# Block operand sums per batch inside attention, and a new order of the last batches, in a gated cross-attention and FFN kernel

## The diff under test

The sums `T1` to `T4` of a batch of the second half are rounded and split in two parts (T1 to T3, then T4), each signalled apart, and those of batch 4 start inside batch 7's attention; the low parts lie in another order in memory. Batch 4's normalising and transposition, batch 5's, and the output product of batch 6 come earlier, and the early weight products (`filler`) take other places between attention's steps. The scale table is loaded and reduced at the start; two later weight blocks are scaled by ScalarE (ahead of that by GpSimd), the first stage block during batch 7. `w2` gets four buffers for three, the high part of the hidden values three for two, and in the last pair the second low part comes after the last sums. Some more waits appear in attention's last steps. Some buffers of attention have new places.

```diff
-            def t_high(n):
+            def t_high(n, first, last):
                 i = n - HT
                 act.wait_ge(diff_ok, 3 * i + 3)
-                act.activation(xH26[:, T1:T4 + 1, :, i * P:(i + 1) * P], Tf[:], ACT.Copy).then_inc(tH_ok, 1)
+                act.activation(xH26[:, first:last + 1, :, i * P:(i + 1) * P], Tf[:, first:last + 1],
+                               ACT.Copy).then_inc(tH_ok, (first == T1) + (last == T4))
...
+            def scale_filler(i):
+                act.wait_ge(fill_in[i], 16)
+                for k in range(2 * KB):
+                    w = F[FW_OF[i]][:, k * P:(k + 1) * P]
+                    a = act.activation(w, w, ACT.Copy, scale=nsc[:, i * 4 * KB + k:i * 4 * KB + k + 1])
+                a.then_inc(filler_scaled, 1)
...
             def h_high(j):
                 p, f = j // 2, j % 2
-                need(act, y_used, j - 1)
-                act.activation(hH[:, j % 2, :], hf[p][:, f, :, :].rearrange("p h n -> p (h n)"), ACT.Copy).then_inc(hH_ok, 1)
+                need(act, y_used, j - 2)
+                act.activation(hH[:, j % 3, :], hf[p][:, f, :, :].rearrange("p h n -> p (h n)"), ACT.Copy).then_inc(hH_ok, 1)
...
             shift(1)
+            relative_scales()
             weights_high(wq_in, Q0, QH, wqH_ok_dve)
...
                 results_21(p)
                 piece(p, 2)
-                if p == FPAIRS - 1:
-                    w2_low(1)
-                    h_low(1)
                 results_12(p)
             piece(FPAIRS - 1, 3)
-            for j in range(2, NCH):
+            for j in range(1, NCH):
                 w2_low(j)
                 h_low(j)
...
             pe.wait_ge(PH_ok, 56)
+            pe.wait_ge(E_ok, 56)
             scores_t(7, 1)
-            filler(0, 0, 1)
+            pe.wait_ge(x2n_ok, 5)
+            pe.wait_ge(mrows, 9)
+            turn4(W2, x2n).then_inc(x2T_ps, 1)
+            pe.wait_ge(E_ok, 57)
+            scores_t(7, 2)
             pe.wait_ge(pL_ok, 55)
             pe.wait_ge(on_ok, 27)
             values(6, 6)
-            pe.wait_ge(E_ok, 57)
-            scores_t(7, 2)
...
+            pe.wait_ge(x2n_ok, 6)
+            pe.wait_ge(b22L_ok, 1)
+            turn4(W2, x2n).then_inc(x2T_ps, 1)
             pe.wait_ge(pL_ok, 63)
             pe.wait_ge(on_ok, 31)
             values(7, 6)
             pe.wait_ge(pL_ok, 64)
             values(7, 7)
-            filler(2, 0, 1)
-            filler(2, 1, 0)
+            pe.wait_ge(h_ok, 1)
+            filler(1, 1, 0)
             pe.wait_ge(on_ok, 32)
             turn4(W1, ON).then_inc(aT_ps, 1)
-            pe.wait_ge(x2n_ok, 5)
-            turn4(W2, x2n).then_inc(x2T_ps, 1)
-            filler(2, 1, 1)
+            pe.wait_ge(E_ok, 64)
+            filler(2, 1, 0)
             pe.wait_ge(aTL_ok, 8)
```

More of the change, by code:

```diff
@@ L50 @@
 NFILL = 5
+NW2 = 4
 NEARLY = 5
@@ L68 @@
 A11, A12, N22, S1, S2, S3, S4 = range(7)
-B22, T1, T2, T3, T4 = range(5)
+T1, T2, T3, T4, B22 = range(5)
+LOW = (2, 3, 4, 1, 0)
 FW_OF = (0, 1, 2, 0, 2)
-FILL_G1, FILL_G, FILL_U1, FILL_U = (1, 5, 6, 13, 17), (2, 10, 7, 15, 19), (3, 11, 8, 14, 18), (4, 12, 9, 16, 20)
-SNAP_G, SNAP_U = (1, 3, 4, 7, 9), (2, 6, 5, 8, 10)
+FILL_G1, FILL_G, FILL_U1, FILL_U = (1, 5, 6, 14, 17), (3, 12, 9, 16, 19), (2, 7, 8, 13, 18), (4, 10, 11, 15, 20)
+SNAP_G, SNAP_U = (1, 3, 4, 8, 9), (2, 5, 6, 7, 10)
 H_FILL = (0, 2, 1, 3, 4)
@@ L226, in build @@
         stage_in = [sem(f"stage_in{c}") for c in range(2)]
-        w2_in = [sem(f"w2_in{c}") for c in range(3)]
+        w2_in = [sem(f"w2_in{c}") for c in range(NW2)]
         x_back = [sem(f"x_back{h}") for h in range(HALVES)]
@@ L507, in _ @@
             sp.wait_ge(p3_ps, 2 * (FPAIRS - 1))
-            for j in range(3):
+            for j in range(NW2):
                 sp.dma_start(w2f[:, j, :], w2[j]).then_inc(w2_in[j], 16)
@@ L512, in _ @@
                 sp.dma_start(residual_home[:, h * HT * DM:(h + 1) * HT * DM], xscr[h]).then_inc(x_back[h], 16)
-            for j in range(3, NCH):
-                sp.wait_ge(y_used, j - 2)
-                sp.dma_start(w2f[:, j % 3, :], w2[j]).then_inc(w2_in[j % 3], 16)
+            for j in range(NW2, NCH):
+                sp.wait_ge(y_used, j - NW2 + 1)
+                sp.dma_start(w2f[:, j % NW2, :], w2[j]).then_inc(w2_in[j % NW2], 16)
             for t in range(0, NBATCH, 2):
@@ L793, in _ @@
             pool.wait_ge(pv_ps, 51)
+            pool.wait_ge(E_ok, 55)
             weight_low(6)
             pool.wait_ge(PH_ok, 56)
+            pool.wait_ge(pL_ok, 52)
+            pool.wait_ge(pv_ps, 52)
+            pool.wait_ge(E_ok, 56)
             weight_low(7)
-            add_out_bias(5)
             scale_filler(2)
             pool.wait_ge(E_ok, 57)
+            pool.wait_ge(pL_ok, 53)
+            pool.wait_ge(pv_ps, 53)
             weight_low(0)
             pool.wait_ge(E_ok, 58)
+            pool.wait_ge(pL_ok, 54)
+            pool.wait_ge(pv_ps, 54)
+            pool.wait_ge(PH_ok, 58)
             weight_low(1)
             pool.wait_ge(PH_ok, 59)
+            pool.wait_ge(pL_ok, 55)
+            pool.wait_ge(E_ok, 59)
+            pool.wait_ge(pv_ps, 55)
             weight_low(2)
+            pool.wait_ge(PH_ok, 60)
             pool.wait_ge(E_ok, 60)
+            pool.wait_ge(pv_ps, 56)
+            pool.wait_ge(pL_ok, 56)
             weight_low(3)
             pool.wait_ge(E_ok, 61)
+            pool.wait_ge(pL_ok, 57)
+            pool.wait_ge(pv_ps, 57)
             weight_low(4)
+            add_out_bias(6)
+            pool.wait_ge(ve2_ok, 6)
+            root2(5)
             pool.wait_ge(PH_ok, 62)
+            pool.wait_ge(E_ok, 62)
             weight_low(5)
@@ L1268, in _ @@
             exp_full(6)
-            exp_half(6)
+            act.wait_ge(st_ps, 56)
+            exp_half(7)
             act.wait_ge(st_ps, 56)
             exp_full(7)
-            exp_half(7)
+            act.wait_ge(st_ps, 57)
+            exp_half(0)
+            act.wait_ge(nb2_ok, 5)
+            normalise2(4)
+            act.wait_ge(pL_ok, 53)
+            exp_full(0)
             act.wait_ge(qh_out, 64)
@@ L1275, in _ @@
             filler_snap(0, 0)
-            act.wait_ge(st_ps, 57)
-            exp_half(0)
+            act.wait_ge(st_ps, 58)
+            act.wait_ge(pL_ok, 54)
+            exp_full(1)
             act.wait_ge(st_ps, 58)
             exp_half(1)
-            exp_full(0)
-            exp_full(1)
+            act.wait_ge(st_ps, 59)
+            exp_half(2)
+            act.wait_ge(st_ps, 59)
+            act.wait_ge(pL_ok, 55)
+            exp_full(2)
+            filler_snap(0, 1)
+            act.wait_ge(st_ps, 60)
+            exp_full(3)
+            act.wait_ge(aT_ps, 7)
+            o_high(W1)
+            act.wait_ge(st_ps, 60)
+            exp_half(3)
+            b22_high(4, W2)
+            act.wait_ge(st_ps, 61)
+            exp_half(4)
+            t_high(4, T1, T3)
+            act.wait_ge(pL_ok, 57)
+            exp_full(4)
+            filler_high(2)
             act.wait_ge(sc_ok, HM_READY)
             filler_tanh(0)
[L1284 to L1296, removed]
+            act.wait_ge(st_ps, 62)
+            exp_half(5)
             act.wait_ge(st_ps, 62)
             exp_full(5)
-            exp_half(5)
+            scale_stage(0, 0)
             act.wait_ge(st_ps, 63)
@@ L1324, in _ @@
             filler_snap(1, 1)
-            t_high(5)
-            b22_high(6, W1)
+            scale_filler(3)
+            t_high(5, T1, T4)
+            b22_high(5, W2)
+            filler_snap(2, 1)
+            filler_tanh(2)
+            filler_high(3)
+            sums_high(0)
+            t_high(6, T1, T4)
             act.wait_ge(nb2_ok, 8)
             normalise2(7)
[L1329 to L1333, removed]
             act.wait_ge(pv_ps, 64)
@@ L1336, in _ @@
             blocks_high(0)
-            filler_tanh(3)
[L1338 to L1344, removed]
+            b22_high(6, W0)
+            filler_tanh(1)
+            scale_filler(4)
+            filler_snap(3, 1)
+            filler_high(4)
+            filler_snap(3, 0)
+            scale_stage(1, 0)
+            t_high(7, T1, T4)
+            filler_snap(4, 0)
+            filler_tanh(3)
+            b22_high(7, W1)
             filler_snap(4, 1)
             scale_stage(1, 1)
-            act.wait_ge(tL_ok, HT)
+            filler_tanh(4)
+            act.wait_ge(tL_ok, 2 * HT)
             for p in range(FPAIRS):
@@ L1506, in b22_low @@
                 dve.wait_ge(b22H_ok, i + 1)
-                dve.tensor_tensor(xL26[:, B22, :, at], bank[:, TWO:2 * TWO].rearrange("p (k n) -> p k n", k=2),
+                dve.tensor_tensor(xL26[:, LOW[B22], :, at], bank[:, TWO:2 * TWO].rearrange("p (k n) -> p k n", k=2),
                                   r32(xH26[:, B22, :, at]), ALU.subtract).then_inc(b22L_ok, 1)
@@ L2031, in _ @@
             dve.wait_ge(o_ps, 5)
-            residual(4, W1)
             dve.wait_ge(x2H_ok, 3)
             x2_low(2, W2)
```

(111 more changed lines are left out.)

173 lines of the change are left out of this document (82 added, 91 removed).

## The computation

```python
x = x + tanh(g_xattn[0]) * xattn(layernorm(x), ctx, ctx, Wq, bq, Wk, bk, Wv, bv, Wo, bo)
x = x + tanh(g_ffn[0]) * ffn(layernorm(x), w1, w1_scale, w3, w3_scale, w2, w2_scale)
# x: (8, 128, 512), 32 query heads and 8 key heads of 16; softmax over 128 keys
# ffn: y = (silu(x @ w1.T) * (x @ w3.T)) @ w2.T, 512 -> 1792 -> 512
# each 128x128 block of a weight has a scale of its own
```

## The kernel as it stood

| | |
|---|---|
| median of 3 runs | 406.48 us (405.43 to 410.04) |
| the profiled execution | 404.99 us, span 403.3 us |
| TensorE matmul busy | 358.1 us (89%) |
| VectorE, ScalarE, GpSimd busy | 261.8, 220.4, 220.8 us |
| granted clock, mean | 0.949 |
| chain that ended last | TensorE 66%, VectorE 9%, ScalarE 8%, DMA 7% |

### One profiled run, no edit

One profiled execution on the slowest core, in us unless ns is written; L12 is line 12 of the kernel. 1 busy time (PEld: TensorE's weight loads), 2 busy tenths in 40 slices (PEclk: granted clock), 3 DMA queues, 4 the chain that ended last, 5 costly groups with the idle time before them and its releaser, 6 DMA issues.

```text
span 403.3 us, 5799 instructions
## 1 busy us (share of the span) xinstructions
PE 358.1 (89%) x2128; PEld 290.5 (72%) x2128; DVE 261.8 (65%) x460; ACT 220.4 (55%) x427; POOL 220.8 (55%) x188
## 2 busy tenths in 40 slices
PE   8979996899998989445489999999999899999976
PEld 6769785787776767334368888887888678888855
DVE  2867789799998676832636787775666943333334
ACT  2661797479899864446377657767223223223210
POOL 7602797399979987203928977979911012222200
PEclk9998999799999999858599999999999999999989
DMA  7989686344560430402202113300034011122204
GB/s 263 339 274 219 201 186 199 80 93 137 122 185 5 137 137 2 156 20 85 104 2 105 55 50 105 104 2 0 1 111 177 0 54 39 39 54 52 52 28 182
DMA packets 17916, 41.89 MB, mean 104 GB/s; under 512 B 2432, under 2 KB 7552, under 8 KB 15680
## 3 DMA queue, kind: packets, MB, share of 16 engines
q1 hardware_dynamic: 17312, 40.47, 33.5%
q10 hardware_dynamic: 576, 1.05, 0.7%
HBM read 30.76 MB, written 9.44 MB: 100 GB/s over the span
## 4 chain that ended last, share of the span: by engine, by line
PE 66%; DVE 9%; ACT 8%; DMA 7%; POOL 4%; SPq 3%; issue 2%; DVEq 0%; ACTq 0%
PE ps L2179 20%; PE ps L2180 19%; PE ps L2181 19%; PE ps L2236 2%; PE ps L2225 2%; POOL PL L560 2%; DMA qscr<-QTL 2%; ACT PH L900 1%; ACT E L897 1%; PE ps L2187 1%; DMA X<-in_x 1%; DVE xL L1514 1%; DMA kscr<-KTL 1%; SPq L289 1%; DMA Kst<-kscr 1%
## 5 line engine op out<-in xcount | busy, mean ns | idle before, releaser
L560 POOL TENSOR_TENSOR PL<-E,PH 128x512 f16<-128x512 f32 x64 | 74.9, 1192 | 13.8 <-ACT PH L900 10.0
L2179 PE MATMUL ps<-xH,WH 128*128 128x512 f32 x156 | 61.7, 395 | 0.0
L2181 PE MATMUL ps<-xH,WL 128*128 128x512 f32 x156 | 61.6, 395 | 0.0
L2180 PE MATMUL ps<-xL,WH 128*128 128x512 f32 x156 | 61.5, 395 | 0.0
L607 POOL TENSOR_TENSOR w2L_f<-w2L_f,gsc 128x512 f32<-128x512 f32 x14 | 14.5, 1044 | 76.6 <-DMA w2L_f<-in_w 76.6
L2179 PE MATMUL ps<-w2H,hH 128*128 128x512 f32 x112 | 44.6, 398 | 4.3 <-DVE h L1608 2.4
L2180 PE MATMUL ps<-w2L,hH 128*128 128x512 f32 x112 | 44.2, 395 | 0.0
L2181 PE MATMUL ps<-w2H,h 128*128 128x512 f32 x112 | 44.1, 394 | 0.0
L897 ACT ACTIVATE E<-ps 128x512 f32<-128x512 f32 x64 | 37.5, 603 | 11.5 <-PE ps L2236 11.4
L1445 DVE TENSOR_REDUCE MX<-ps 128x8 f32<-128x1024 f32 x32 | 39.0, 1220 | 7.0 <-PE ps L2225 6.7
L924 ACT ACTIVATE TA<-ps,hm 128x512 f32<-128x512 f32 x28 | 19.0, 680 | 37.8 <-DVE ps L1589 17.2
(11 more groups left out here) (148 smaller groups left out, 881.3 us busy)
## 6 DMA issues: line engine op xcount, KB each, us to landing
X<-in_w SPq DMA_DIRECT2D x7, 1024.0 KB, 4.7
Qst<-qscr SPq DMA_DIRECT2D x21, 256.0 KB, 4.6
w2L_f<-in_w SPq DMA_DIRECT2D x14, 256.0 KB, 2.6
FL_f<-in_w SPq DMA_DIRECT2D x5, 512.0 KB, 5.8
ct<-in_ctxt SPq DMA_DIRECT2D x8, 256.0 KB, 4.1
X<-in_x SPq DMA_DIRECT2D x8, 256.0 KB, 5.2
xscr<-X SPq DMA_DIRECT2D x2, 1024.0 KB, 4.6
X<-xscr SPq DMA_DIRECT2D x2, 1024.0 KB, 7.0
```

What stands on the lines that cost most here:

```text
L560: pool.tensor_tensor(PL[:, g % NL, :], E[:, g % NE, :], PH[:, g, :], ALU.subtract).then_inc(pL_ok, 1)
L2179: pe.matmul(out_ap, aH, bH, start=start, stop=False, skip_group_check=resumed)
L2180: pe.matmul(out_ap, aH, bL, start=False, stop=False, skip_group_check=resumed)
L2181: return pe.matmul(out_ap, aL, bH, start=False, stop=stop, skip_group_check=resumed)
```

## Forecast, written ahead of the run

TensorE was taken to bound the kernel, busy 358 of 403 us. Waits 10, clock 3 and last stage 1, less 2 for added work, made 12 us: 394.5 us predicted, range 386 to 405.

## On the chip

Run time went down by 8.8%.

The changed kernel takes 371.35 us (369.74 to 372.49, 4 runs) beside 406.36 us for the kernel before (4 runs): ratio 0.912, 95% interval 0.9053 to 0.9187. The profiled execution took 371.82 us with a span of 369.8 us, 33.5 us less than the 403.3 us before.

The account below looks back on a forecast made before the run.

Parts of the forecast that it names:

- Where the time is lost: Between last attention steps and first block products: TensorE idles 22 us from 150 to 210 us, 19.3 in two waits.
- the two waits should shrink by about half: 10 us of 19.3.: After attention, TensorE's waits for normalised tokens (10.8 us) and a bank-freeing ScalarE copy (8.5 us) shrink, giving 10 us.
- batch 7's serial chain: Between attention and block products: output product, residual, statistics, root, normalising; the new order shortens but can't hide it.
- The clock: Between attention and block products: with fewer gaps, some 3 us of the clock loss come back.
- 26 half-speed steps: After attention, about 26 matmul steps take 0.43 us where later ones take 0.23, costing another 5 us.
- The last stage: At the turn to it, a third buffer and the order of the low parts should give back 1 us.
- one wait of 2.4 us: TensorE's wait for the low part of the hidden values, put at the turn to the last stage.
- The cost to attention: More VectorE and ScalarE work between attention steps, plus two weight blocks' scaling moved to ScalarE: 2 us set against the gain.
- The way to a slower kernel: In attention, one late value holds up in-order engines: 5 us of new waits, 411 us; slower by over 1% had chance 0.10.
- the deduction: The 2 us subtracted for delayed exponentials and quotients in attention and two weight blocks' scaling moved from GpSimd to ScalarE.

## Afterwards

### Why the forecast had the direction right and the size wrong

**The main cause.** Before, TensorE stood idle for 22.0 of the 57.0 us between the last attention scores and the first block product, and ran in it at a mean clock of 0.76. After the change the same stretch takes 31.6 us, with 2.6 us idle and clock 1.00. That is 25.4 of the 33.5 us that the profiled span lost (403.3 to 369.8 us): 19.3 us of idle time and 6.1 us of clock. The cause is order: the work of the last batches, and the copies that free a bank, no longer stand so long behind one another in the engines' lists. One batch's round, first of all the subtraction that starts its block sums on VectorE, followed the round of the batch ahead 10.8 us later before and follows it 5.4 us later now. No single part that was put back undoes this. With the block sums of batch 4 put back behind attention the stretch takes 36.4 us, with the first stage block scaled late 37.0, with batches 6 and 7 normalised late 32.0, with all three 42.0 us and the kernel 381.12 us. So these parts make 10.4 us. Some 15 us stay even then, with rounds 5.6 us apart and the last one 15.6 us earlier than before. Which of the remaining changes keeps this pace is open: the rest of VectorE's list, the places of the early weight products and of batch 6's output product in TensorE's, the order of the copies, or the scaling of two weight blocks taken from GpSimd.

**Where the time is lost (right).** The forecast put the loss between the last attention steps and the first block products, and into two waits of 19.3 us, for normalised tokens and for copies that free a bank. Both all but vanished: 1.0 us is left of the first and nothing of the second.

**The step that failed: "the two waits should shrink by about half: 10 us of 19.3."** All of the 22.0 us but 2.6 went. What was to keep the other half is batch 7's serial chain (output product, residual, statistics, root, normalising), which the forecast said can't be hidden; it worked out no length for it. In the trace before, the chain from batch 7's residual to its transposition takes 12.4 us, and its block sums start another 12.7 us later; after the change it is 6.8 and 1.1 us. The seven instructions from the residual to the normalising last 3.3 us in all. The rest is time in which they stood in the engines' lists behind other batches' work. The rounds of the last four batches started 10.8 us apart; in the changed kernel they start 5.4 us apart, and 5.5 us apart even with all four behind attention.

**The clock (mis-sized).** 3 us were forecast and 6.1 came back in this stretch. The loss was put at 26 half-speed steps of 0.2 us, 5 us, and only part was expected to return. In the changed kernel the granted clock is 1.00 from 151 to 183 us. How much of it returns is in part luck: with only an unused spacer tile put back to its old size, TensorE was idle for even less of this stretch (1.7 us), and yet the clock was 0.66 from 170 to 175 us and 1.4 us more were busy. The Trainium skill's page TensorE: Matmul & The Clock Gate (What's actually happening) says that throttled is the default state and that activity releases it, with two states, half and full; the traces agree on the two states, with matmul steps of 0.43 us behind the long waits and of 0.23 us elsewhere.

**The last stage (mis-sized).** 1 us was forecast; the trace gives 5.5 us, and with the old last stage alone put back the changed kernel took 378.79 us, 7.4 more. The forecast counted one wait of 2.4 us and took part of it. It put this wait at the turn to the last stage; it lies near the stage's end (384.8 to 387.3 us), where the last high part waited for one of two buffers, and the third buffer removes it whole. At the turn the forecast overlooked a second wait, of 1.9 us, for the last hidden values. And it left out the clock: of the 5.5 us, 3.9 are idle time and 1.6 the clock, 0.86 from 380 to 390 us before. With the old last stage in the changed kernel the clock fell behind both waits (0.86 in the 12 us around the turn, 0.95 in 32 us around the late one), which is why that kernel lost more than 5.5 us.

**The block stage (missed).** No term stood for it. It is 2.3 us shorter because an unused spacer tile grew from 24 to 120 values a partition: with that number alone put back the stage takes 108.2 us again, against 105.9, at clock 1.00 in both.

**The cost to attention (missed the other way).** 2 us were set against the gain for extra work between attention's steps. The last scores start at 151.3 us before and 151.0 after: ScalarE and VectorE took the work in time in which they had waited. In the last 11 us before these scores they are busy for 10.3 us each, against 7.9 before. The way to a slower kernel, one late value holding up attention, didn't happen.

**The sum.** Forecast: 10 + 3 + 1 - 2 = 12 us. Measured in the traces: 19.3 + 6.1 + 5.5 + 2.3 + 0.3 = 33.5 us. The missing 21.5 us are 9.3 of waits, 3.1 of clock there, 4.5 of the last stage, 2.3 of placement and 2.3 of the deduction.

**What single reorderings give.** In the kernel before, normalising batches 6 and 7 first brought 402.11 us; with the stage scaled between the last exponentials and one copy earlier it was 397.90; with VectorE's list changed too 396.73. Each edit shortened the wait that it aimed at, and a wait for something else grew: first copies (7.4 us), then a low part of weights (6.4), then copies (4.4) and tokens (4.6) again. Of the 25.4 us, 10.7 were had in that way.

### What to carry to other kernels

Where several in-order engines pass small pieces around, the spacing of the rounds in a trace can be a property of the lists and no lower bound: add up the durations of a chain's own instructions (3.3 of 12.4 us here) before calling it unavoidable. Here the change that reorders all lists took nearly the whole idle time, and edits of one or two lists gave back a part, since the next wait took over. Look up in the timeline where a wait lies and what its last releaser waited for, before a remedy is priced. When matmuls run back to back with no wait, compare their pace between the kernels too: a tile that moved can be worth as much as a wait.

### What the runs showed of the hardware that was not expected

- The pace of these back-to-back matmuls depends on where tiles lie in SBUF. With no wait and the clock at 1.00, the block stage of the same instructions takes 108.2 us with a spacer of 24 values a partition and 105.9 with 120, that is, with everything behind it 384 bytes further. The median instruction shows 393 and 389 ns. The w2 products have 389 ns in both. Which operand's place does it was not tried, and the kernel with the small spacer in the changed code ran once.
- VectorE's subtraction of two SBUF tiles of 128x1024 takes 1.22 us, but 2.37 and 3.38 us in two of the four that the kernel before executes, when GpSimd was scaling or subtracting in SBUF. The timeline of VectorE, before:

```profile
164.57 2.37 DVE L1514 TENSOR_TENSOR xL<-Tf,xH 128x1024 fp32r<-128x1024 f32 x1 [1.21 <-ACT xH L894]
...
190.81 1.22 DVE L1514 TENSOR_TENSOR xL<-Tf,xH 128x1024 fp32r<-128x1024 f32 x1
...
199.45 3.38 DVE L1514 TENSOR_TENSOR xL<-Tf,xH 128x1024 fp32r<-128x1024 f32 x1
```

  and that of GpSimd beside each of them:

```profile
163.96 1.90 POOL L571 TENSOR_TENSOR FL_f<-FL_f,nsc 128x1024 f32<-128x1024 f32 x1
...
190.87 2.28 POOL L584 TENSOR_TENSOR WL_f<-X 128x512 f32<-128x512 f32 x1
...
196.08 5.67 POOL L599 TENSOR_TENSOR WL<-WL_f,WH 128x1024 fp32r<-128x1024 f32 x2
```

  The Trainium skill's page SBUF — State Buffer (Who interferes with whom) says that a VectorE instruction with two SBUF inputs contends with a GpSimd instruction that reads SBUF. These rows agree. At 190.81 us it was GpSimd that paid: its subtraction that began just after, at 190.87 us, took 2.28 us (median of its seven, 1.31), and VectorE's 1.22. In the changed kernel two such scalings went to ScalarE; what that is worth was not isolated.
